# A vision tower with a mixture of experts on one core: the centre tap on ScalarE, the experts' results scatter-added into a table, and the up projection reordered over six banks

## The edit

The centre tap of the depthwise convolution goes from VectorE to ScalarE, right behind the GELU that makes its input; VectorE keeps eight taps. In the up projection all passes of full height come first, then all passes of 64 rows, in the order of banks (2,3), (4,5), (0,1); a tile uses six banks, and the turned rows lie in the upper halves of banks 0 and 1. A row of the sorted array carries its gate, computed ahead of the first scatter; the tile's result is multiplied with it on VectorE and added by the scatter itself into a table in DRAM, which is set to H + X ahead of the first scatter. At the end the table is copied to the output, without VectorE. Tiles behind the last used one point at filler rows.

```diff
+        sums = nc.dram_tensor("sums", (ROWS + 2 * 128, E), F32).ap()
...
-        def up_bank(v, c):
-
-            return ps[:, 2 * ((v + c // 2) % 2) + c % 2, 0:ET]
+        def up_bank(c):
+
+            return ps[:, c, 0:ET]
         def turned(h):
-            return ps[:, 4, h * ET:(h + 1) * ET]
+            return ps[:, h, ET:2 * ET]
...
+            sp.dma_start(sums[ROWS:].rearrange("(a p) e -> p a e", p=128), filler[:, :, 0:E]).then_inc(sums_set, 16)
+            sp.dma_start(sums[0:ROWS].rearrange("(b t) e -> b t e", t=NTOK), H[:]).then_inc(sums_set, 16)
             load_rows(0, 1)
             run_tiles(sp, lambda i, v: (load_rows(i, v + 2) if inside(i, v + 2) else None,
                                         load_b2(i, v) if inside(i, v) else None))
             sp.wait_ge(y_out, 32 * TILES)
-            sp.wait_ge(up_mm, 3 * TILES)
-            by_token = results[0:SLOTS].rearrange("(b t j) e -> b t j e", b=NIMG, j=TOPK)
-            for c, (s, m) in enumerate(CMB):
-                sp.dma_start(Y[:, s:s + m], by_token[:, s:s + m]).then_inc(y_back[c], 16)
-            for c, (s, m) in enumerate(CMB):
-                sp.wait_ge(combined, c + 1)
-                sp.dma_start(out[:, s:s + m, :], H[:, s:s + m, :]).then_inc(stored, 16)
-            sp.wait_ge(stored, 16 * len(CMB))
+            part = ROWS // OUTS
+            for c in range(OUTS):
+                sp.dma_start(out.rearrange("b t e -> (b t) e")[c * part:(c + 1) * part], sums[c * part:(c + 1) * part]
+                             ).then_inc(stored, 16)
+            sp.wait_ge(stored, 16 * OUTS)
...
-                    pool.indirect_dma_start(results[:], bass.IndirectOffsetOnAxis(ap=dest[v % 4][:, a:a + 1], axis=0),
-                                            yt[v % 2][:, a, :], None).then_inc(y_out, 16)
+                    pool.indirect_dma_start(sums[:], bass.IndirectOffsetOnAxis(ap=dest[v % 4][:, a, 0:1], axis=0),
+                                            yt[v % 2][:, a, :], None, compute_op=ALU.add).then_inc(y_out, 16)
...
+            pool.wait_ge(sums_set, 32)
...
+                if v or not isinstance(i, int):
+                    pe.wait_ge(gelu_done, 3 * t)
...
-                for p in range(3):
-                    pe.wait_ge(gelu_done, 3 * t + p + 2)
+                pe.wait_ge(gelu_done, 3 * t + 3)
+                for p in UPS:
+                    if p == 0 and inside(i, v + 1):
+                        pe.wait_ge(xf_done, t + 3)
                     for c in (2 * p, 2 * p + 1):
-                        pe.matmul(up_bank(v, c), w1s[u][:, 128 * c:128 * c + 128], xf[u][:, 0, :], start=True, stop=False)
+                        pe.matmul(up_bank(c), w1s[u][:, 128 * c:128 * c + 128], xf[u][:, 0, :], start=True, stop=False)
+                for p in UPS:
                     for c in (2 * p, 2 * p + 1):
                         rows = slice(64 * (c % 2), 64 * (c % 2) + 64)
-                        last = pe.matmul(up_bank(v, c), w1s[u][rows, HID + 128 * p:HID + 128 * p + 128], xf[u][rows, 1, :],
+                        last = pe.matmul(up_bank(c), w1s[u][rows, HID + 128 * p:HID + 128 * p + 128], xf[u][rows, 1, :],
                                          start=False, stop=True)
                     last.then_inc(up_mm, 1)
...
-                pe.wait_ge(y_ready, t + 2)
+                pe.wait_ge(y_steps, 2 * t + 2)
...
+                for j in range(3):
+                    y = slice(4 * j, 4 * j + 4)
+                    act.wait_ge(gelu0_done, 3 * n + j + 1)
+                    act.activation(acc[u][:, y], g0[u][:, y], ACT.Identity, scale=wdw[:, k % NGRP, 4:5]
+                                   ).then_inc(center_done, 1)
...
+                    if a == 2 and h == 1 and s == PARTS[0][1] + 4:
+                        gate_exp(0)
+
+            def gate_exp(k):
+                s0, m = PARTS[k]
+                act.wait_ge(e_ready, k + 1)
+                act.activation(gg[:, 1, s0:s0 + m], gg[:, 0, s0:s0 + m], ACT.Exp).then_inc(e_exp, 1)
...
-                if inside(i, v):
-                    gelu(i, v, 0)
-                if inside(i, v + 1):
                     out_of_turn(i, v + 1)
                 if inside(i, v):
-                    gelu(i, v, 1)
-                    gelu(i, v, 2)
+                    for p in range(3):
+                        gelu(i, v, p)
...
-                dve.wait_ge(gelu0_done, 3 * (n + 1))
-                dve.wait_ge(pw_done, 3 * (n - 1) + 6)
-                for t, (tap, dy, dx) in enumerate(RECTS):
+                dve.wait_ge(center_done, 3 * (n + 1))
+                for t, (dy, dx) in enumerate(TAPS):
                     (oy, iy), (ox, ix) = span(dy), span(dx, BI)
-                    o, src, w = acc[u][:, oy, ox], g0[u][:, iy, ix], wdw[:, g, tap:tap + 1]
-                    if t == 0:
-                        ins = dve.tensor_scalar(o, src, w, None, ALU.mult)
-                    else:
-                        dve.wait_ge(dwtap, 8 * n + t)
-                        ins = dve.scalar_tensor_tensor(o, src, w, o, ALU.mult, ALU.add)
-                    ins.then_inc(dw_done if t == 8 else dwtap, 1)
+                    o, src, w = acc[u][:, oy, ox], g0[u][:, iy, ix], wdw[:, g, 3 * dy + dx + 4:3 * dy + dx + 5]
+                    if t:
+                        dve.wait_ge(dwtap, 7 * n + t)
+                    ins = dve.scalar_tensor_tensor(o, src, w, o, ALU.mult, ALU.add)
+                    ins.then_inc(dw_done if t == 7 else dwtap, 1)
...
+                link(dve.tensor_tensor(gg[:, 0, part], top[:, part, 1], top[:, part, 0], ALU.subtract))
+                dve.sem_inc(e_ready, 1)
+                dve.wait_ge(e_exp, k + 1)
+                link(dve.tensor_scalar(gg[:, 0, part], gg[:, 1, part], 1.0, None, ALU.add))
+                link(dve.reciprocal(g12[:, 0, part], gg[:, 0, part]))
+                link(dve.tensor_tensor(g12[:, 1, part], gg[:, 1, part], g12[:, 0, part], ALU.mult))
+                link(dve.tensor_copy(XS[:, part, E + 1:E + 2], g12[:, 0, part].unsqueeze(2)))
...
-                dve.wait_ge(y_steps, t + 1)
-                dve.tensor_tensor(yt[u][:], yt[u][:], banks[:, :, E:2 * E], ALU.add).then_inc(y_ready, 1)
+                dve.wait_ge(y_steps, 2 * t + 1 + 2)
+                dve.tensor_tensor(yt[u][:], yt[u][:], banks[:, :, E:2 * E], ALU.add).then_inc(y_steps, 1)
+                dve.wait_ge(y_steps, 2 * t + 2 + 2)
+                for a in range(2):
+                    last = dve.tensor_scalar(yt[u][:, a], yt[u][:, a], dest[v % 4].bitcast(F32)[:, a, 1:2], None, ALU.mult)
+                last.then_inc(y_ready, 1)
...
-            for c, (s, m) in enumerate(CMB):
-                dve.wait_ge(y_back[c], 16)
-                for j in range(TOPK):
-                    for t in range(s, s + m):
-                        last = dve.scalar_tensor_tensor(H[:, t, :], Y[:, t, j, :], g12[:, j, t:t + 1], H[:, t, :],
-                                                        ALU.mult, ALU.add)
-                    link(last)
-                dve.sem_inc(combined, 1)
```

More of the change, by code:

```diff
@@ L78 @@
 DBANK = 6
+UPS = (1, 2, 0)
 PARTS = ((0, 12), (12, 14))
-CMB = [(0, 7), (7, 7), (14, 6), (20, 6)]
+ROWS = NIMG * NTOK
+OUTS = 4
 def bc(ap, dim, n):
@@ L114, in lane @@
     return 64 * (r // RH2) + C1 * (r % RH2)
-RECTS = [(4, 0, 0)] + [(3 * (dy + 1) + dx + 1, dy, dx) for dy in (-1, 0, 1) for dx in (-1, 0, 1) if dy or dx]
+TAPS = [(dy, dx) for dy in (-1, 0, 1) for dx in (-1, 0, 1) if dy or dx]
 ORDER1 = (0, 2, 1, 3)
@@ L229, in vit_tower @@
         X = sb("X", [128, NTOK, E], to=att)
-        XS = sb("XS", [128, NTOK, E + 1], to=att)
+        XS = sb("XS", [128, NTOK, E + 2], to=att)
         N = XS[:, :, 0:E]
@@ L254, in vit_tower @@
         pos = sb("pos", [128, TOPK, NTOK], I32, to=att)
-        id2 = sb("id2", [128, NTOK], I32, to=att)
-        filler = sb("filler", [128, 2, E + 1], to=att)
+        filler = sb("filler", [128, 2, E + 2], to=att)
         full = sb("full", [128, NEXP, MAXT], to=att)
@@ L268, in vit_tower @@
         fill_r = sb("fill_r", [128, NEXP], I32)
-        back = ExitStack()
-        Y = sb("Y", [128, NTOK, TOPK, E], to=back)
-        back.close()
         W1 = sb("W1", [128, NEXP, 3 * HID // 2])
         W2 = sb("W2", [128, NEXP, HC * E])
-        xt = [sb(f"xt{u}", [128, 2, E + 1]) for u in range(2)]
-        dest = [sb(f"dest{v}", [128, 2], I32) for v in range(4)]
+        xt = [sb(f"xt{u}", [128, 2, E + 2]) for u in range(2)]
+        dest = [sb(f"dest{v}", [128, 2, 2], I32) for v in range(4)]
         xf = [sb(f"xf{u}", [128, 2, ET]) for u in range(2)]
@@ L287, in vit_tower @@
         all_values = nc.dram_tensor("all_values", (NIMG, NTOK, E), F32).ap()
-        sorted_x = nc.dram_tensor("sorted_x", (NEXP * ECAP, E + 1), F32).ap()
-        results = nc.dram_tensor("results", (SLOTS + 2 * 128, E), F32).ap()
+        sorted_x = nc.dram_tensor("sorted_x", (NEXP * ECAP, E + 2), F32).ap()
+        sums = nc.dram_tensor("sums", (ROWS + 2 * 128, E), F32).ap()
```

(40 more changed lines are left out.)

## The computation

```python
def region_layer_dw(x, wdw, sdw, bdw, wpw, spw, bpw):      # 7x7 regions, each with its own weights
    B, C, H, W = x.shape
    h, w = (H // G, W // G)                                # 12 x 12
    xr = x.reshape(B, C, G, h, G, w).transpose(0, 2, 4, 1, 3, 5).reshape(B, G * G * C, h, w)
    y = gelu(bn(conv(xr, wdw, 1, 1, groups=G * G * C), sdw, bdw))   # depthwise 3x3: nine taps
    y = bn(conv(y, wpw, 1, 0, groups=G * G), spw, bpw)
    xr = y + xr
    ...
x = gelu(bn(conv(x, w0, 1, 1), s0, b0))
x = region_layer_dw(x, wdw, sdw, bdw, wpw, spw, bpw)
...
h = h + attn(layernorm(h));  x = layernorm(h)              # 128 x 26 tokens of E = 192
x = x + proj(softmax(q k) v)
xn2 = layernorm(x).reshape(-1, C)
top_vals, top_idx = top_k(xn2 @ w_gate, 2)
gates = softmax(top_vals)
def body(acc, p):                                          # 8 experts, HID = 768
    w1, bb1, w2, bb2, g = p
    return acc + g[:, None] * (gelu(xn2 @ w1 + bb1) @ w2 + bb2)
...
return h + (x + moe_out)
```

## Where the time went without the edit

| | |
|---|---|
| median of 3 runs | 1878.73 us (1876.48 to 1889.78) |
| the profiled execution, its own time | 1880.95 us |
| its span | 1879.1 us |
| mean granted TensorE clock | 0.855 of full |
| TensorE busy / VectorE busy / ScalarE busy / GpSimd busy | 77% / 78% / 42% / 36% of the span |
| chain that ended last, by engine | VectorE 39%, TensorE 33%, GpSimd 13% |
| chain, the line of eight taps (L1231) / the centre tap (L1228) | 29% / 3% |
| 200 to 800 us (convolutions) | VectorE busy 587.16 of 600, ScalarE 364.44, TensorE 477.31, clock 0.85 |
| 1550 to 1700 us (experts) | TensorE busy 150.00 of 150, VectorE 103.48, ScalarE 73.91, GpSimd 31.85, clock 1.00 |
| all DMA, last of the 40 slices | 179 GB/s |

### Profiler output for the unedited kernel

One profiled execution on the slowest core, in us unless ns is written; L12 is line 12 of the kernel. 1 busy time (PEld: TensorE's weight loads), 2 busy tenths in 40 slices (PEclk: granted clock), 3 DMA queues, 4 the chain that ended last, 5 costly groups with the idle time before them and its releaser, 6 DMA issues.

```text
span 1879.1 us, 33460 instructions
## 1 busy us (share of the span) xinstructions
PE 1445.5 (77%) x11529; PEld 861.8 (46%) x11529; DVE 1460.2 (78%) x1819; ACT 793.3 (42%) x1636; POOL 675.8 (36%) x1031
## 2 busy tenths in 40 slices
PE   3777878777788887776688988588788049999992
PEld 1233333333333333334645557544468037777772
DVE  3999999999999999992589986557765326666675
ACT  0466566556566656653312221333322024444440
POOL 0222322322232232231368782089951722222221
PEclk9878988897897888887899986789966569999996
DMA  3333433443343343331132230153315211111114
GB/s 112 100 97 99 112 95 89 114 104 98 98 110 98 100 112 98 99 71 27 51 71 52 46 55 1 38 100 55 65 18 217 99 56 53 52 52 52 52 45 179
DMA packets 126709, 152.28 MB, mean 81 GB/s; under 512 B 20023, under 2 KB 109473, under 8 KB 126081
## 3 DMA queue, kind: packets, MB, share of 16 engines
q1 hardware_dynamic: 108385, 117.33, 23.1%
q0 software_dynamic: 18208, 33.39, 7.7%
HBM read 86.38 MB, written 20.88 MB: 57 GB/s over the span
## 4 chain that ended last, share of the span: by engine, by line
DVE 39%; PE 33%; POOL 13%; issue 8%; ACT 2%; DMA 2%; SPq 2%; DVEq 0%; POOLq 0%; ACTq 0%
DVE acc L1231 29%; POOL kbd L588 10%; PE ps L921 5%; PE ps L940 4%; PE ps L924 3%; POOL sorted_x L605 3%; DVE acc L1228 3%; PE ps L653 2%; PE ps L798 2%; PE ps L823 2%; PE ps L941 2%; PE ps L708 1%; PE ps L672 1%; PE ps L885 1%; PE ps L886 1%
## 5 line engine op out<-in xcount | busy, mean ns | idle before, releaser
L1231 DVE SCALAR_TENSOR_TENSOR acc<-g,wdw,acc 128x1936 f32<-128x1936 f32 (+1 forms) x320 | 744.6, 2327 | 11.3
L433 POOL DMA_DIRECT2D patches<-g x392 | 219.0, 592 | 644.8 <-ACT g L989 623.4
L588 POOL TENSOR_TENSOR kbd<-qkT,headmask 96x156 f32<-96x156 f32 x512 | 319.8, 660 | 159.1 <-ACTq L1068 91.4
L653 PE MATMUL ps<-xin,w 45*64 45x384 f32 x2880 | 251.9, 502 | 34.7 <-DMA xin<-in_windows_dram 30.6
L672 PE MATMUL ps<-acc,wpw 64*64 64x384 f32 x960 | 147.0, 686 | 169.7 <-ACT acc L974 150.0
L653 PEld LDWEIGHTS ps<-xin,w 45*64 45x64 f32 x2880 | 121.4, 138 | 159.5 <-issue 93.6
L974 ACT ACTIVATE acc<-acc,sbdw 128x768 f32<-128x768 f32 x120 | 103.5, 925 | 194.3 <-DVE acc L1231 184.9
L966 ACT ACTIVATE g<-ps,sb 128x768 f32<-128x768 f32 x120 | 119.0, 992 | 124.0 <-PE ps L653 123.9
L621 POOL DMA_INDIRECT results<-yt,dest x66 | 67.0, 1015 | 262.1 <-DVE yt L1447 244.1
L672 PEld LDWEIGHTS ps<-acc,wpw 64*64 64x64 f32 x960 | 49.2, 187 | 244.4 <-issue 240.4
L989 ACT ACTIVATE g<-ps,bpw 128x192 f32<-128x192 f32 x480 | 155.4, 440 | 12.2 <-PE ps L677 11.0
(11 more groups left out here) (142 smaller groups left out, 2175.6 us busy)
## 6 DMA issues: line engine op xcount, KB each, us to landing
xin<-in_windows_dram SPq DMA_DIRECT2D x160, 236.2 KB
patches<-g SPq DMA_DIRECT2D x392, 54.0 KB
patches<-g POOLq DMA_DIRECT2D x392, 54.0 KB, 2.7
vrep<-all_values SPq DMA_DIRECT2D x64, 312.0 KB
W<-in_W_dram SPq DMA_DIRECT2D x16, 576.0 KB, 11.2
xt<-sorted_x SPq DMA_DIRECT2D x33, 193.0 KB, 2.4
all_values<-XS SPq DMA_DIRECT2D x26, 192.0 KB, 2.0
b2e<-in_L_ffn_b_dram SPq DMA_DIRECT2D x33, 96.0 KB, 2.9
```

Source lines behind the costliest of these rows:

```text
L433: eng.dma_start(patches[k % 2][:, h, r, :], g3[k % 2][row0:row0 + C1, r // RH2, :, :]).then_inc((q_loaded if h else p_loaded)[k % 2], 16)
L588: last = pool.tensor_tensor(kbd[sub % 2][:, h, j, :].rearrange("p (g k) -> p g k", g=6), bc(qkT[u][:, 2 + h, :, 4 * sub + j], 1, 6), bc(he ...
L653: last = pe.matmul(rowsof(64 * h, 64, 4 * j + 2 * side, 2), w0[rows, dx, :], xin[k % 2][rows, h, 2 * j:2 * j + 2, dx * BI:dx * BI + ROW], ...
L1231: ins = dve.scalar_tensor_tensor(o, src, w, o, ALU.mult, ALU.add)
```

## Timing with the edit

The kernel now needs 3.4% less time.

The changed kernel takes 1815.51 us (median of 4 runs, 1813.37 to 1822.21) against 1877.61 us for the kernel before, measured beside it (4 runs): a ratio of 0.9663, 95% interval 0.9622 to 0.9704, or 62 us less. The profiled execution took 1813.37 us, its span is 1811.5 us, 67.6 us under the one before; of each kernel's runs the profiled one lay on the side that widens this, above the median before (1880.95) and lowest of the four after.

A forecast was written before the change was run, and what follows sets the result against it. VectorE was taken to bound the convolutions and TensorE the experts, with a tail of load, sum and store. The terms -46 - 26 - 9 + 12 make -69 us, so 1810 us, with 1788 to 1840 holding it 8 times in 10.

The forecast's parts named there:

- the convolutions: Convolution steps: without the centre tap VectorE's step lasts 18.9 us; 57 us off over 40 steps, 46 kept.
- the up projection: Experts: six height changes a tile become two, 0.2 us for each of four saved, 26 us over 33 tiles.
- the end: Tail of 27 us: a DRAM copy replaces load, sum and store; with a slower last scatter it saves about 9 us.
- the costs at the experts' start: Set-up of the experts: about 10 us for H queued ahead and 1.5 us for the gates, entered as +12.
- the 11 us held back for ScalarE: Convolutions: of 57 us only 46 were kept, since some steps have less room on ScalarE.
- the steps with the second convolution: Convolution steps that also hold the second convolution: less room on ScalarE, so 46 of 57 us were kept.
- the GELUs hide behind the down projection: Experts: the GELUs, now together at the tile's end, were to be hidden by the down projection.
- the copy: Tail: a DRAM copy of 2.56 MB at 179 GB/s takes 14 us and some 2 to start.
- the table's setting: Experts' start: the 2.56 MB of H are queued ahead of the second tile's rows, about 10 us lost.
- The gates ahead of the first routing scatter: Before the first routing scatter: computing the gates there costs 1.5 us.
- The way to a slower end: Experts: adding scatters at 12 us a pair would pace the 33 tiles, ending about 1920 us; chance of slower 0.04.

## Afterwards

### Why the prediction was right

Forecast were 1810 us, 69 us less; measured were 1815.5, 62 us less. The mechanisms were the right ones. The sizes of the terms were off by 4 to 6 us each, in both directions: the convolutions gave 41 for 46, the up projection 22 for 26, the end 13 for 9, and the costs at the experts' start came to 6.5 for 12, as read from the two traces, whose spans lie 67.6 us apart. These errors nearly cancel, so that the sum came so close is in part luck; which stages gain, and in what order of size, is not.

**The main cause is the centre tap, which VectorE no longer does.** VectorE bounds the convolutions: before, a step took 20.2 us, of which the tap was 1.42; now a step takes 18.8, and the last tap ends 41.1 us earlier. With the tap put back alone the kernel took 1850.08 us, 34.6 more than the change, and 29 less than the kernel before beside it (1879.03). The prediction counted 57 us for 40 steps and kept 46; the term that was mis-sized is the 11 us held back for ScalarE, which came to 15.7. VectorE's waits for ScalarE rose from 10.0 to 25.7 us, and 56.6 - 15.7 gives the 41. The prediction looked for this in the steps with the second convolution. Short waits of 1.2 to 1.7 us are there and account for 4 of the 15.7, and the start for 2; but 9.4 stand at the two returns of ScalarE's loop. A return costs ScalarE about 8 us in either kernel: it stops for 4.9 and 4.4 us in the change (4.6 and 4.7 before), and the rest, 3 to 4 us, it stands soon after, in the change for TensorE alone. Before, its 5.7 us of idle time a step took most of that up, and VectorE waited 2.2 and 2.3 us; with 2.3 us left it waits 7.3 and 6.6. With ScalarE's new passes shortened to 16 elements the waits fell by 8.8 us and the time by 11, from 1813.54 to 1802.49 us; some 6 of the 8.8 are the passes' own length, and 3 came with a shorter wait for TensorE at the first return. That the rest stays because VectorE's step is shorter and leaves the other engines less time is argued, not shown by a run. The Trainium skill, in "Runtime: NRT & Kernel Launch", section "Instruction fetch mechanics", says that a taken branch whose target isn't in the window already held forces a fetch before execution can go on. The traces agree that ScalarE stands at the return with nothing else to wait for; they don't show what it fetches.

**The up projection gives what was counted for a tile, and less over the stage.** The prediction took 0.2 us for each of four saved changes between full and 64-row passes, 0.8 us a tile; measured are 9.50 and 8.71 us. With the passes alternating again in the same six banks a tile took 9.50 us, and the stage from the first up pass to the last down pass 316.5 us against 293.1. So it is the order, not the number of banks. Of 33 x 0.79 = 26 us the stage gave back 22.4, because the first two tiles became longer: 9.66 and 10.40 us, against 8.15 and 9.50 before. Behind the first, TensorE waited 2.96 us for the GELUs, which there have no down projection to hide behind (before it waited 0.49), and the stage's first 20 us run partly at the lower clock, at 0.88 of full in the mean, as the windows of the change show (us, length, busy time and instructions of TensorE, its loads, VectorE, ScalarE and GpSimd, granted clock, DMA share, GB/s):

```profile
1486.00:1500.00 14.00, 4.89 (x24) 3.24 (x25) 2.29 (x3) 4.54 (x8) 0.00 (x0) 0.50 0.70 247
1500.00:1520.00 20.00, 17.04 (x97) 13.52 (x96) 10.48 (x21) 10.20 (x21) 0.00 (x0) 0.88 0.10 25
1520.00:1760.00 240.00, 240.00 (x1600) 202.71 (x1599) 195.15 (x358) 123.33 (x277) 89.13 (x56) 1.00 0.37 57
```

TensorE has waited for rows and the clock is at 0.50, the lower level, 1.2 GHz; from 1520 on it is 1.00, 2.4 GHz. In the kernel before, the first 20 us of the stage had 0.92, and of the 3.7 us that are missing from the 26 the longer wait for the GELUs is 2.5; the rest isn't taken apart. The first two tiles' twelve full-height loads took 3.87 and 4.14 us, later ones 2.46. That the GELUs hide behind the down projection was right from the second tile on: TensorE is busy for 240.00 of the 240 us from 1520. The Trainium skill states in "TensorEngine Tiling (Array Packing)", section "Key Properties", that changing the tiling mode drains TensorE. The trace agrees as far as it goes: the loader idles 0.33 us at each change between 128 and 64 rows, and its loads follow each other within a run of one height; whether the 0.33 us are that drain it doesn't show.

**The tail was better than counted, the start of the experts cost less.** For the end, slower last scatters included, the prediction had -9; measured are -17.0 for the copy and +3.9 for the scatters, -13. The term that was too large is the copy: 16 us were counted, 14 of them at 179 GB/s, and it took 10.4. For the table's setting, which the second tile's rows queue behind, about 10 us were counted and 5.3 came: the 2496 KB landed 9.1 us after their issue, and TensorE waited 6.45 us for the rows. The gates ahead of the first routing scatter were counted at 1.5 us; the time from GpSimd's last key product to the first routing scatter went from 56.64 to 57.83 us, 1.2 more. With the table alone, that is, neither of the other two parts, the kernel took 1875.76 us against 1879.03, 3 us less, and its stretches of set-up, last scatter and tail add up to -7.

**The way to a slower end did not come.** The prediction's way there asked for adding scatters of 12 us a pair, with the pairs one after the other. They are slower, 1.55 us to issue each in place of 0.96 and a median of 3.6 us to land in place of 2.4, so a pair takes 1.85 + 3.5 = 5.4 us at the end (1795.77 to 1801.13), well under a tile's 8.71. Only behind the last down pass, where the last pairs follow each other without a tile between them, does the order of the pairs show: 3.9 us.

### What to carry to other kernels

Work moved off the engine that bounds a stage is worth its full time only as far as the receiving engine's idle time also covers its irregular stops, here the return of its loop, which cost ScalarE about 8 us before and after; read the slack at those places, not in a typical step. Group TensorE passes by height where all banks allow it: four changes less a tile were worth 0.79 us of 9.50; but what then comes late must have work to hide behind, and in the first tile the GELUs had none. Where results are only to be summed, letting the scatter add them and copying in DRAM can replace a load, a sum and a store, but look at what the table's setting is queued ahead of: of the 17 us that the tail gave here, 9 went at the set-up and the last scatters.

### What the runs showed of the hardware that was not expected

- A copy within DRAM of 2496 KB in four transfers took 10.4 us from the first issue to the end of the span, and a store of as many KB from SBUF landed after 9.1 us; the 179 GB/s of the last slice before was no limit.
- ScalarE's stop at a return of its loop was 2.9 to 5.4 us in all other kernels, with and without the centre passes, but 9.86 and 9.73 us in the run that left the centre passes out of the steps. Why stays open.
- The stretch from VectorE's last tap to the first token row took 32 or 37 us, whichever kernel ran. With the longer stretch TensorE's mean granted clock there was 0.68 (808 to 845 us of the change), with a shorter one 0.76 (849 to 882 us before).
